# TensorE issues the convolution's second half ahead of the transposes of beta*h, and VectorE does the whole variance ahead of the embeddings' low halves

## The chip, the cores and the metric

The kernel runs on one core of one Trainium2 chip. Its engines are TensorE (PE; PEld is its weight load), VectorE (DVE), ScalarE (ACT) and GpSimd (POOL); SyncE (SP) issues DMAs. Each engine works through its own instructions in order, and semaphores order the engines against each other. The metric is the time of one execution in microseconds (us). The 423.87 us of the kernel before is the median of three runs.

## The reference

For each of 16 sequences of 1024 tokens (arrays of 1024 features) the reference computes three stages:

```python
h = tanh(concat(wte[x], wte[shift1(x)], ..., wte[shift15(x)]) @ w1 + b1) @ w2 + b2
h = h + attn(layernorm(h))          # autocorrelation, top 6 lags, softmax, shifted sum
h = h + layernorm(h) @ W.T + bias + sum_e w_e * (layernorm(h) @ A_e.T) @ Bf_e.T
```

The embeddings of 16 shifted tokens times w1 are a causal convolution over the tokens with 16 taps (64 channels in, 64 out). For these inputs the autocorrelation's largest lag is zero by a wide margin, so attention returns its input: the second line scales the centred h. The kernel decides this at the end from a certificate (cert, verdict, flag) and holds a general branch that is not entered here. Both layer norms then need only the variance of a row of h @ w2 + b2, which is a quadratic form in the 64 values after tanh, and the whole tail is one product per 128 tokens: out = a * ([h, beta*h] @ [w2c; G]) + mean with a few rank-one terms, where a = 1 + 1/std, beta is the second norm's 1/std, and G holds w2c times the weights of the last stage.

## The kernel before

Work is cut into 16 sequences, and each sequence into eight tiles of 128 tokens. A function `step` on each engine does one round: the front of sequence a (gathered embeddings to h), the middle of sequence b = a - 1 (variance, beta, factors) and the back of sequence c = a - 2 (the eight output tiles). Eighteen rounds, numbered 0 to 17, run: 0 to 3 are written out (0 has only the front, 1 the front and the middle), 4 to 15 stand in a hardware loop of two rounds per pass on TensorE, DVE, ACT and SP (4 to 13 on GpSimd, whose rounds 14 and 15 are written out), and 16 and 17 are written out without a front. The order within a round is written by hand for each engine; nothing plans it.

Products with fp32 accuracy use pairs of a high and a low half (`_hi`, `_lo`, `et_hl`, `et_hh`): three products per output half, and 12 per half of the convolution.

**TensorE, one round** (lines 1126 to 1182). The output tiles go in pairs: `even_tile(q)` (six products, L1050), `four_rank_terms(q)` (four small products, L1076, which finish the even tile and open the odd one), `odd_tile(q)` (six products). In order: even tile 0 and its four-rank terms; `transpose_h` (L1101) and `moments_of(0)` (L1113); `transpose_rows` (L1091) of the gathered embeddings; odd tile; `moments_of(1)`; tile pair 1; `conv_half(0)` (L987, L990); tile pair 2; four transposes of beta*h, `bh_row`, a part of u_rows (L1167), which wait for u_ready; four transposes of x_row (L1173), which wait for x_ready; `conv_half(1)`; tile pair 3. An even tile waits until the last even tile's banks were evicted, the four-rank terms until the last odd tile's were. Even tile 0 waits for the high and low halves of u and for xT as well. `conv_half(0)` waits for et_lo, et_top and et_back, `conv_half(hh)` for the eviction of the half before it (shifts_added).

**DVE, one round** (lines 793 to 859). `tile_out(i)` (L670) evicts half of output tile i; ACT's `tile_out` (L494) does the other half. In order: tile 0; `variance(0)` (L767 to L772, for four tiles, waits for h_row from ACT and moments_of(0)); `keep_et_lo` (L748, two subtractions); tile 1; `variance(1)`; var (L806, var_ready); `keep_et_top` (L753, the copy et_hh that the convolution reads); tiles 2 and 3; the certificate (L818 to L823); the low halves of h (L826, L827); `add_shifts(0)` (L758); tile 4; `scale_h` (L781, beta*h, signals u_ready; L783 to L790 fill x_row, signal x_ready); tile 5; low halves of u's second part (L851); `add_shifts(1)`; tiles 6 and 7.

**GpSimd, one round** (lines 419 to 450): an index copy; four of the eight gathers for the next sequence (L402); a wait for var; seven small steps (L430 to L442: var_eps, a power, a, a squared, var2, var2_eps, a power that gives beta); a copy of h (L446); the other four gathers.

**ACT, one round** (lines 525 to 575): tile 0; h_row (L530); the high halves of the embeddings (L504); tile 1; `keep_et_back` (L510); tiles 2 and 3; the high halves of h (L547 to L549); `keep_odd(0)` (L517); tile 4; `take_tanh(0)` (L522); tile 5; high halves of u's second part (L566, after L1167); xT (L568, after L1173); `keep_odd(1)`; `take_tanh(1)`; tiles 6 and 7.

In round 1 DVE also makes the weights' halves, and SP spreads eight rows of `extra` with DMAs that the first four-rank terms of round 2 wait for.

Of the kernel before, what the change touches and what calls it, by code (L numbers as in the profile page):

```python
# [67 lines left out]
def tower_kernel(nc, ids, wte, w1, b1, w2, b2, wT, bias, aT, bfT, coeffs, scales,  # L68
                 ident, dft, idft, acf, lags, out, force_general=False):
    ctx = ExitStack()  # L70
    with ctx:
# [213 lines left out]
        def in_step(k, g, u):  # L285

            return isinstance(g, int) and 2 * g + u == k
# [105 lines left out]
        @block.gpsimd  # L393
        def _(pool):
            def gather(s, p, uses):

                ge(pool, et_done, uses)
                pool.tensor_copy(idx_now[p][:, :], ids_sb[:, bass.ds(NT * s, NT)]).then_inc(idx_ready, 1)
                wait_alone(pool, idx_ready, s + 1, pool_passed)

            def gather_rows(p, i):
                pool.indirect_dma_start(  # L402
                    gathered[p][:, i, :], None, wte,
                    bass.IndirectOffsetOnAxis(ap=idx_now[p][:, i:i + 1].bitcast(U32), axis=0),
                ).then_inc(rows_gathered[p], 16)

            pool.wait_ge(ids_in, 16)
            gather(0, 0, 0)
            for i in range(NT):
                gather_rows(0, i)  # L410
            pool.memset(x_row[:, :, :, :].bitcast(F32), 0.0)
            pool.memset(minus_half[:, :], -0.5)
            pool.memset(g_ones[:, :], 1.0)
            pool.memset(cert_max[:, :], -3.0e38)
            pool.memset(h_row[:, :, E:E + 1], 2.0).then_inc(zeros_set, 1)
            pool.wait_ge(zeros_set, 1)
            pool.memset(x_row[:, :, :, 0:2].bitcast(F32), 1.0).then_inc(zeros_set, 1)

            def step(g, u, front, mid, back, last=False):
                a, b = 2 * g + u, 2 * g + u - 1  # L420
                more = front and not last
                if more:

                    gather(a + 1, 1 - u, a)
                    for i in range(NT // 2):
                        gather_rows(1 - u, i)
                if mid:
                    pb = 1 - u
                    wait_alone(pool, var_ready, b + 1, pool_passed)
                    pool.tensor_scalar(var_eps[:, :], var[:, :], EPS, None, ALU.add).then_inc(scal_step, 1)  # L430
                    wait_alone(pool, scal_step, 7 * b + 1, pool_passed)
                    pool.tensor_tensor(inv_std[:, :], var_eps[:, :], minus_half[:, :], ALU.pow).then_inc(scal_step, 1)  # L432
                    wait_alone(pool, scal_step, 7 * b + 2, pool_passed)
                    pool.tensor_scalar(a_sb[pb][:, :], inv_std[:, :], 1.0, None, ALU.add).then_inc(scal_step, 1)
                    wait_alone(pool, scal_step, 7 * b + 3, pool_passed)
                    pool.tensor_tensor(a_sq[:, :], a_sb[pb][:, :], a_sb[pb][:, :], ALU.mult).then_inc(scal_step, 1)
                    wait_alone(pool, scal_step, 7 * b + 4, pool_passed)
                    pool.tensor_tensor(var2[:, :], a_sq[:, :], var[:, :], ALU.mult).then_inc(scal_step, 1)
                    wait_alone(pool, scal_step, 7 * b + 5, pool_passed)
                    pool.tensor_scalar(var2_eps[:, :], var2[:, :], EPS, None, ALU.add).then_inc(scal_step, 1)  # L440
                    wait_alone(pool, scal_step, 7 * b + 6, pool_passed)
                    pool.tensor_tensor(beta[:, :], var2_eps[:, :], minus_half[:, :], ALU.pow).then_inc(scal_step, 1)  # L442
                    if in_step(1, g, u):
                        pool.wait_ge(g_done, 1)
                    pool.wait_ge(h_ready, b + 1)
                    pool.tensor_copy(h_all[:, bass.ds(NT * E * b, NT * E)].rearrange("p (i e) -> p i e", i=NT),  # L446
                                     h_row[:, :, 0:E]).then_inc(h_saved, 1)
                if more:
                    for i in range(NT // 2, NT):
                        gather_rows(1 - u, i)  # L450

            for k in range(FIRST):
                step(k // 2, k % 2, True, k >= 1, k >= 2)
            with pool.Fori(FIRST // 2, NSEQ // 2 - 1) as g:
                step(g, 0, True, True, True)
                step(g, 1, True, True, True)
            for k in range(NSEQ - 2, NSEQ + 2):
                step(k // 2, k % 2, k < NSEQ, k <= NSEQ, True, last=k == NSEQ - 1)


            pool.wait_ge(v_dve, 1)
            pool.partition_all_reduce(verdict[:, 4:5], verdict[:, 3:4], P, bass.bass_isa.ReduceOp.max).then_inc(v_pool, 1)

            pool.wait_ge(flag_set, 1)
            need = pool.value_load(flag[0:1, 0:1], min_val=0, max_val=1)
            with pool.If(need != 0):
                with pool.Fori(0, NSEQ * NT) as t:
                    for n in range(2):

                        pool.wait_ge(g_dve, 10 * t + (2, 7)[n])  # L470
                        pool.tensor_tensor(g_row[:, 4 * n + 1:4 * n + 2], g_row[:, 4 * n:4 * n + 1],
                                           minus_half[:, 0:1], ALU.pow).then_inc(g_pool, 1)
# [3 lines left out]
        def _(act):  # L476
# [20 lines left out]
            def step(g, u, front, mid, back):  # L497
# [62 lines left out]
                    tile_out(c, u, 5)  # L560
                if back and not front:
                    tile_out(c, u, 6)
                if mid:
                    act.wait_ge(ut_done, b + 1)
                    for odd_tiles in range(2):
                        nc.scalar.copy(tiles_of(u_hi[pb][E:P, :], odd_tiles), pair_bank(sum_ps, odd_tiles)).then_inc(hi_kept, 1)  # L566
                    act.wait_ge(xt_done, b + 1)
                    nc.scalar.copy(xT[pb][:, :], et_ps[:, :]).then_inc(xt_kept, 1)  # L568
                if front:
                    keep_odd(1)  # L570
                if front:
                    take_tanh(1)
                if back and front:
# [39 lines left out]
        def _(dve):  # L613
# [121 lines left out]
            def step(g, u, front, mid, back):  # L735
# [58 lines left out]
                    tile_out(c, u, 0)  # L794
                if mid and not in_step(1, g, u):
                    variance(0)
                if front:
                    keep_et_lo()
                if back:
                    tile_out(c, u, 1)  # L800
# [2 lines left out]
                if mid:  # L803
                    variance(1)
                    dve.wait_ge(quad_ready, 2 * b + 2)
                    nc.vector.tensor_scalar(var[:, :], quad[:, :], last_moments[:, 0:1], None, ALU.add).then_inc(var_ready, 1)  # L806
                if front:
                    keep_et_top()
                if in_step(0, g, u):
# [27 lines left out]
                    g_lo_half()  # L837
                if back:
                    tile_out(c, u, 4)
                if mid and not in_step(1, g, u):  # L840
                    scale_h()
                if not front and not mid:
                    give_verdict()
                if back:
                    tile_out(c, u, 5)
                if back and not front:
                    tile_out(c, u, 6)
                if mid:
                    for odd_tiles in range(2):
                        dve.wait_ge(hi_kept, 2 * b + odd_tiles + 1)  # L850
                        nc.vector.tensor_tensor(tiles_of(u_lo[pb][E:P, :], odd_tiles), pair_bank(sum_ps, odd_tiles),  # L851
                                                tiles_of(u_hi[pb][E:P, :], odd_tiles).bitcast(F32), ALU.subtract).then_inc(lo_kept, 1)
                if in_step(0, g, u):
                    keep_xa()
                if front:
                    add_shifts(1)
                if back and front:
                    tile_out(c, u, 6)
                if back:
# [101 lines left out]
        def _(pe):  # L961
# [78 lines left out]
            def step(g, u, front, mid, back):  # L1040
# [120 lines left out]
                if back and not front:  # L1161
                    even_tile(3)
                    four_rank_terms(3)
                if mid:
                    pe.wait_ge(u_ready, b + 1)
                    for j in range(NT // 2):
                        last = tr(sum_ps[:, P * j:P * (j + 1)], bh_row[:, 2 * j:2 * j + 2, :].rearrange("p i e -> p (i e)"),  # L1167
                                  ident_sb[:, :])
                    last.then_inc(ut_done, 1)
                    pe.wait_ge(x_ready, b + 1)  # L1170
                    ge(pe, et_lo_kept, 2 * (a + front))
                    for q in range(NT // 2):
                        last = tr(et_ps[:, P * q:P * (q + 1)],  # L1173
                                  x_row[:, 2 * q:2 * q + 2, :, :].bitcast(F32).rearrange("p i d x -> p (i d x)"), ident_sb[:, :])
                    last.then_inc(xt_done, 1)
                if front:
                    conv_half(1)
                if back and front:
                    even_tile(3)
                    four_rank_terms(3)  # L1180
# [136 lines left out]
```

## Time and profile before

| what | us |
|---|---|
| median of 3 runs | 423.87 (423.7 to 424.0) |
| the profiled execution, own time | 423.58 |
| its span, first to last instruction | 421.4 |
| TensorE busy | 393.4 |
| DVE busy | 281.5 |
| ACT busy | 243.2 |
| GpSimd busy | 228.7 |

The profile is of one execution. A span is the time from the first to the last instruction; the profiled execution's own time is 2.2 us more. Matmuls overlap in the pipeline, so that the starts of successive ones tell their rate, and their recorded ends do not. "Idle before" is the time in which an engine had nothing running ahead of an instruction, with the instruction that ended it. The granted clock is the share of TensorE's full clock of 2.4 GHz in a stretch of time.

### The profile page before, as it was taken

Reading aid. Unit: us, or ns where it says so; the run is one execution under the profiler, and the core shown is the slowest. Engines: PE = TensorE matmul, PEld = TensorE weight load, DVE = VectorE, ACT = ScalarE, POOL = GpSimd, SP = SyncE. Lnnn points to the kernel's source line nnn. Section 1 sums busy time; section 2 is a strip of 40 time slices with the busy share of each in tenths; the row PEclk is TensorE's granted clock in tenths of the full one; section 3 lists DMA queues with packets and bytes.
Section 4 is the critical chain, followed back from the end, with each engine's and each line's share of the span. In section 5 each row is a group of like instructions: output and inputs, shape, how many; then the busy total and the mean of one; then the engine's idle time right before and its main releaser. Section 6 shows DMA issues by size and latency. Waiting matters only on the chain.

```text
span 421.4 us, 6537 instructions
## 1 busy us (share of the span) xinstructions
PE 393.4 (93%) x1918; PEld 282.5 (67%) x1918; DVE 281.5 (67%) x606; ACT 243.2 (58%) x359; POOL 228.7 (54%) x283
## 2 busy tenths in 40 slices
PE   2799989999999999999999999999999999999793
PEld 2674367777767776767767677777677677777461
DVE  3615868676767768585867776785858586776642
ACT  3214057675756666575667566666657576765532
POOL 5760874747474847557474748385656745222100
PEclk9999999999999999999999999999999999999897
DMA  5587015364553645654636455455456363545465
GB/s 103 162 269 310 1 33 199 124 256 165 207 214 139 236 165 202 218 202 158 265 115 239 181 192 213 136 220 197 199 194 229 126 266 143 220 178 201 198 271 233
DMA packets 27684, 79.86 MB, mean 190 GB/s; under 512 B 6186, under 2 KB 7482, under 8 KB 27668
## 3 DMA queue, kind: packets, MB, share of 16 engines
q1 hardware_dynamic: 23572, 75.46, 46.6%
q0 software_dynamic: 4096, 4.20, 4.7%
q8 instruction: 8, 0.13, 0.1%
q14 instruction: 8, 0.07, 0.0%
HBM read 12.40 MB, written 67.12 MB: 189 GB/s over the span
## 4 chain that ended last, share of the span: by engine, by line
PE 57%; POOL 14%; DVE 14%; issue 7%; ACT 3%; DMA 2%; POOLq 1%; SPq 1%; DVEq 0%; ACTq 0%
PE o_ps L1050 26%; PE conv_ps L987 9%; PE conv_ps L990 5%; PE o_ps L1076 5%; POOL beta L442 5%; POOL inv_std L432 4%; PE o_ps L1021 3%; DVE et_hl L748 3%; DVE u_rows L781 3%; DVE obuf L670 3%; PE sum_ps L1167 2%; PE et_ps L1173 2%; DVE prod L767 2%; POOL gathered L402 2%; ACT u_rows L530 2%
## 5 line engine op out<-in xcount | busy, mean ns | idle before, releaser
L402 POOL DMA_INDIRECT gathered<-in_wte,idx_now x128 | 128.0, 1000 | 44.1 <-issue 34.3
L494 ACT ACTIVATE obuf<-o_ps,mean_sb,a_sb 128x512 f32<-128x512 f32 x128 | 99.7, 779 | 83.8 <-PE o_ps L1076 52.9
L670 DVE TENSOR_SCALAR obuf<-o_ps,a_sb,mean_sb 128x512 f32<-128x512 f32 x128 | 102.2, 807 | 45.2 <-PE o_ps L1076 30.7
L1050 PE MATMUL o_ps<-w_hi,u_hi 128*128 128x512 f32 x256 | 109.4, 427 | 2.8 <-DVE obuf L670 1.9
L1050 PE MATMUL o_ps<-w_hi,u_lo 128*128 128x512 f32 x256 | 101.8, 398 | 0.0
L1050 PE MATMUL o_ps<-w_lo,u_hi 128*128 128x512 f32 x256 | 101.6, 397 | 0.0
L987 PE MATMUL conv_ps<-et_hl,shift_hi 128*128 128x512 f32 (+1 forms) x264 | 69.8, 407 | 1.0 <-DVE hT L758 0.5
L1050 PEld LDWEIGHTS o_ps<-w_hi,u_hi 128*128 128x128 f32 x256 | 48.2, 188 | 23.7 <-issue 15.7
L430 POOL TENSOR_SCALAR var_eps<-var 128x8 f32<-128x8 f32 x16 | 7.9, 493 | 101.0 <-DVE var L806 89.0
L987 PEld LDWEIGHTS conv_ps<-et_hl,shift_hi 128*128 128x128 f32 x264 | 49.8, 197 | 11.8 <-DVE hT L758 0.8
L1050 PEld LDWEIGHTS o_ps<-w_lo,u_hi 128*128 128x128 f32 x256 | 48.4, 189 | 11.6
L1050 PEld LDWEIGHTS o_ps<-w_hi,u_lo 128*128 128x128 f32 x256 | 48.5, 190 | 8.0
L758 DVE TENSOR_TENSOR hT<-conv_ps,odd 64x512 f32<-64x512 f32 x32 | 21.9, 683 | 38.4 <-ACT odd L517 38.0
L517 ACT COPY odd<-conv_ps 64x512 f32<-64x512 f32 (+1 forms) x32 | 18.7, 584 | 37.2 <-PE conv_ps L990 37.2
L990 PE MATMUL conv_ps<-et_hh,shift_lo 128*128 128x512 f32 (+1 forms) x132 | 36.8, 401 | 0.0
L1076 PE MATMUL o_ps<-extra,xT 8*128 8x512 f32 x256 | 32.7, 498 | 1.6 <-DMA extra<-extra 0.5
L442 POOL TENSOR_TENSOR beta<-var_eps,minus_half 128x8 f32<-128x8 f32 x16 | 32.3, 2021 | 2.3 <-POOL var_eps L440 1.8
L522 ACT ACTIVATE hT<-hT,b_col 64x512 f32<-64x512 f32 x32 | 22.9, 715 | 13.5 <-DVE hT L758 13.5
L1076 PEld LDWEIGHTS o_ps<-extra,xT 8*128 8x128 f32 x256 | 12.7, 183 | 26.0 <-issue 25.0
L990 PEld LDWEIGHTS conv_ps<-et_hh,shift_lo 128*128 128x128 f32 x132 | 25.7, 197 | 5.8
L432 POOL TENSOR_TENSOR inv_std<-var_eps,minus_half 128x8 f32<-128x8 f32 x16 | 27.2, 1700 | 2.3 <-POOL var_eps L430 1.8
L748 DVE TENSOR_TENSOR et_hl<-et_ps,et_hl 64x512 fp32r<-64x512 f32 x32 | 22.1, 689 | 5.5 <-ACT et_hl L504 4.5
(132 smaller groups left out, 448.9 us busy)
## 6 DMA issues: line engine op xcount, KB each, us to landing
out<-obuf SPq DMA_DIRECT2D x63, 1024.0 KB, 4.1
h_all<-in_wT SPq DMA_DIRECT2D x4, 1024.0 KB, 10.0
gathered<-in_wte,idx_now POOLq DMA_INDIRECT x128
aT_sb<-in_aT SPq DMA_DIRECT2D x1, 1024.0 KB, 5.6
bfT_sb<-in_bfT SPq DMA_DIRECT2D x1, 1024.0 KB, 13.5
obuf<-in_w SPq DMA_DIRECT2D x2, 256.0 KB, 4.5
extra<-xbar_twice SPq DMA_DIRECT2D x1, 512.0 KB, 3.8
out<-obuf SPq DMA_DIRECT2D x1, 512.0 KB, 3.9
```

Of the source, the lines that this page charges most:

```text
L402: pool.indirect_dma_start(gathered[p][:, i, :], None, wte, bass.IndirectOffsetOnAxis(ap=idx_now[p][:, i:i + 1].bitcast(U32), axis=0),).the ...
L432: pool.tensor_tensor(inv_std[:, :], var_eps[:, :], minus_half[:, :], ALU.pow).then_inc(scal_step, 1)
L442: pool.tensor_tensor(beta[:, :], var2_eps[:, :], minus_half[:, :], ALU.pow).then_inc(scal_step, 1)
L494: nc.scalar.activation(obuf[:, q, i % 2, 0:512], o_ps[:, 2 * (i % 2), :], ACT.Identity, bias=mean_sb[pc][:, i:i + 1], scale=a_sb[pc][:, i: ...
L522: nc.scalar.activation(hT[u][rows, 0:HALF], hT[u][rows, 0:HALF], ACT.Tanh, bias=b1_col[rows, 0:1]).then_inc(tanh_done, 1)
L670: nc.vector.tensor_scalar(obuf[:, q, i % 2, 512:L], o_ps[:, 2 * (i % 2) + 1, :], a_sb[pc][:, i:i + 1], mean_sb[pc][:, i:i + 1], ALU.mult, ...
L748: nc.vector.tensor_tensor(lo, pair_bank(et_ps, odd_tiles), hi.bitcast(F32), ALU.subtract).then_inc(et_lo_kept, 1)
L758: nc.vector.tensor_tensor(hT[u][E * hh:E * hh + E, 0:HALF], conv_ps[0:E, :], odd[0:E, cols], ALU.add).then_inc(shifts_added, 1)
L987: mm(conv_ps[:, 0:width], shift_hi[:, 2 * m:2 * m + 2, :], et_hl[u][:, col - 2 * m:col - 2 * m + width], start=(m == 0), stop=False)
L990: last = mm(conv_ps[:, 0:width], shift_lo[:, 2 * m:2 * m + 2, :], et_hh[u][:, col - 2 * m:col - 2 * m + width], start=False, stop=(m == J ...
L1050: last = mm(o_ps[:, 2 * (i % 2) + n, :], lhsT, rhs[:, 512 * n:512 * (n + 1)], start=(i % 2 == 0 and f == 0), stop=(i % 2 == 1 and f == len ...
L1076: ins = mm(o_ps[:, k, :], xT[u][rows, P * q:P * (q + 1)], extra[0][rows, 512 * (k % 2):512 * (k % 2 + 1)], start=(k >= 2), stop=(k < 2))
```

## The change

Five orders are altered; no instruction is added or taken away.

- TensorE: `conv_half(1)` comes ahead of the transposes of beta*h and x_row, in all rounds with a front.
- DVE: in rounds with a front and a back (2 to 15), `keep_et_lo` comes behind `variance(1)` and var, ahead of `keep_et_top`. In rounds 0 and 1 it stays.
- DVE: tile 5 (and `give_verdict`, in the last round) comes ahead of `scale_h`, and `add_shifts(1)` ahead of the low halves of u's second part.
- ACT: `keep_odd(1)` comes ahead of the high halves of u's second part and xT.
- GpSimd: three gathers ahead of the wait for var and five behind beta, instead of four and four.

```diff
@@ gpsimd @@
-                    for i in range(NT // 2):
+                    for i in range(3):
                         gather_rows(1 - u, i)
...
-                    for i in range(NT // 2, NT):
+                    for i in range(3, NT):
                         gather_rows(1 - u, i)
@@ scalar @@
+                if front:
+                    keep_odd(1)
                 if mid:
                     act.wait_ge(ut_done, b + 1)
...
                     nc.scalar.copy(xT[pb][:, :], et_ps[:, :]).then_inc(xt_kept, 1)
-                if front:
-                    keep_odd(1)
@@ vector @@
                 if mid and not in_step(1, g, u):
                     variance(0)
-                if front:
+                if front and (not back or in_step(1, g, u)):
                     keep_et_lo()
                 if back:
                     tile_out(c, u, 1)
...
                     nc.vector.tensor_scalar(var[:, :], quad[:, :], last_moments[:, 0:1], None, ALU.add).then_inc(var_ready, 1)
+                if front and back:
+                    keep_et_lo()
                 if front:
                     keep_et_top()
...
                 if back:
                     tile_out(c, u, 4)
+                if not front and not mid:
+                    give_verdict()
+                if back:
+                    tile_out(c, u, 5)
                 if mid and not in_step(1, g, u):
                     scale_h()
-                if not front and not mid:
-                    give_verdict()
-                if back:
-                    tile_out(c, u, 5)
                 if back and not front:
                     tile_out(c, u, 6)
+                if front:
+                    add_shifts(1)
                 if mid:
                     for odd_tiles in range(2):
...
-                if front:
-                    add_shifts(1)
                 if back and front:
                     tile_out(c, u, 6)
@@ tensor @@
+                if front:
+                    conv_half(1)
                 if mid:
                     pe.wait_ge(u_ready, b + 1)
...
                     last.then_inc(xt_done, 1)
-                if front:
-                    conv_half(1)
                 if back and front:
                     even_tile(3)
```

## Rows read from the trace of the kernel before

**Rows 1.** Waits of the whole execution: engine, line, releaser, us in total, times, longest.
```profile
PEld sum_ps L1167 <- DVE u_rows L781: 10.7, 14, 0.9
PEld et_ps L1173 <- issue: 2.5, 12, 0.2
```
**Rows 2.** Chain that ended last, in one loop round: start us, us, what.
```profile
234.41 1.09 DVE u_rows L781
```
**Rows 3.** Timeline, TensorE, first transposes of h: start us, us, line, operation, idle before.
```profile
62.37 0.66 PE L1101 MATMUL sum_ps<-ident_sb,hT 128*128 128x128 f32 x4
...
107.02 0.66 PE L1101 MATMUL sum_ps<-ident_sb,hT 128*128 128x128 f32 x4
...
336.67 0.66 PE L1101 MATMUL sum_ps<-ident_sb,hT 128*128 128x128 f32 x4
...
381.48 0.66 PE L1101 MATMUL sum_ps<-ident_sb,hT 128*128 128x128 f32 x4
```
**Rows 4.** Timeline, TensorE, one loop round.
```profile
211.76 0.39 PE L1050 MATMUL o_ps<-w_lo,u_hi 128*128 128x512 f32 x1
212.65 0.66 PE L1167 MATMUL sum_ps<-ident_sb,u_rows 128*128 128x128 f32 x4 [0.50 <-DVE u_rows L781]
...
219.98 0.39 PE L1050 MATMUL o_ps<-w_hi,u_hi 128*128 128x512 f32 x1
...
226.75 0.51 PE L1076 MATMUL o_ps<-extra,xT 8*128 8x512 f32 x4
...
228.69 2.02 PE L987 MATMUL conv_ps<-et_hl,shift_hi 128*128 128x512 f32 x8
230.54 1.09 PE L990 MATMUL conv_ps<-et_hh,shift_lo 128*128 128x512 f32 x4
```
**Rows 5.** Timeline, DVE, the same round.
```profile
224.35 1.41 DVE L748 TENSOR_TENSOR et_hl<-et_ps,et_hl 64x512 fp32r<-64x512 f32 x2
225.79 0.81 DVE L670 TENSOR_SCALAR obuf<-o_ps,a_sb,mean_sb 128x512 f32<-128x512 f32 x1
226.52 0.42 DVE L767 TENSOR_TENSOR prod<-sum_ps,u_rows 128x260 f32<-128x260 f32 x1
...
227.56 0.23 DVE L806 TENSOR_SCALAR var<-quad,last_moments 128x8 f32<-128x8 f32 x1
227.71 0.68 DVE L753 CAST et_hh<-et_hl 64x1024 fp32r<-64x1024 f32 x1
```
**Rows 6.** Timeline, ACT, the same round.
```profile
224.91 0.78 ACT L494 ACTIVATE obuf<-o_ps,mean_sb,a_sb 128x512 f32<-128x512 f32 x1 [0.22 <-PE o_ps L1050]
```
**Rows 7.** Timeline, POOL, last gather behind beta.
```profile
216.38 0.95 POOL L402 DMA_INDIRECT gathered<-in_wte,idx_now  x1 [0.30 <-issue]
```
**Rows 8.** Timeline, TensorE, rounds 1 and 2.
```profile
55.20 0.60 PE L1167 MATMUL sum_ps<-ident_sb,u_rows 128*128 128x128 f32 x4
...
56.75 2.12 PE L987 MATMUL conv_ps<-et_hl,shift_hi 128*128 128x512 f32 x8 [0.52 <-DVE hT L758]
...
61.94 0.50 PE L1076 MATMUL o_ps<-extra,xT 8*128 8x512 f32 x4 [0.54 <-DMA extra<-extra]
```
**Rows 9.** Timeline, DVE, round 1.
```profile
58.09 1.41 DVE L851 TENSOR_TENSOR u_lo<-sum_ps,u_hi 64x512 fp32r<-64x512 f32 x2
```
**Rows 10.** Timeline, ACT, round 1.
```profile
59.83 0.58 ACT L517 COPY odd<-conv_ps 64x511 f32<-64x511 f32 x1 [0.55 <-PE conv_ps L990]
```
**Rows 11.** Timeline, TensorE, round 16.
```profile
393.19 0.72 PE L1050 MATMUL o_ps<-w_hi,u_hi 128*128 128x512 f32 x1 [1.88 <-DVE obuf L670]
```
**Rows 12.** Stretches: us, busy PE PEld DVE ACT POOL, granted clock, DMA share, GB/s.
```profile
394.00:395.00 1.00, 1.00 (x4) 0.72 (x4) 0.91 (x3) 0.00 (x0) 0.00 (x0) 0.50 0.00 0
```
**Rows 13.** Timeline, POOL, round 1.
```profile
42.56 2.06 POOL L432 TENSOR_TENSOR inv_std<-var_eps,minus_half 128x8 f32<-128x8 f32 x1
```
**Rows 14.** Timeline, DVE, rounds 1 and 16.
```profile
43.87 0.69 DVE L697 CAST u_hi<-w2c 1x1024 fp32r<-1x1024 f32 x1
...
391.19 1.00 DVE L827 TENSOR_TENSOR u_lo<-hT 64x512 fp32r<-64x512 f32 x1
```

More of the change, by code:

```diff
@@ L839, in step @@
                     tile_out(c, u, 4)
-                if mid and not in_step(1, g, u):
-                    scale_h()
                 if not front and not mid:
@@ L845, in step @@
                     tile_out(c, u, 5)
+                if mid and not in_step(1, g, u):
+                    scale_h()
                 if back and not front:
                     tile_out(c, u, 6)
+                if front:
+                    add_shifts(1)
                 if mid:
```

## The prediction

> **What bounds the kernel now.** Read the waits first [rows 1]: in 14 of the 16 rounds that transpose beta*h, the weight load of L1167 sat idle for DVE's product u_rows (L781), 10.7 us in all, and in 12 rounds that of L1173 for 2.5 us more behind the small x_row instructions that follow the product. Then the chain [rows 2]: the product at 234.41 ends in front of the transposes, and it is itself late because GpSimd's seven steps from var to beta begin only at var (L806, 227.56, [rows 5]). The starts of L1101 give the length of a round [rows 3]. Rounds 4 to 13, in the loop, take 336.67 - 107.02 = 229.65 us, 22.97 each. Rounds 2, 3, 14 and 15, written out, take 44.65 + 44.81 = 89.46, or 22.37: there GpSimd's chain is shorter and the wait almost gone. So TensorE is the bound, with holes, and 14 rounds decide. I sum against the profiled execution, 423.58 us (span 421.4), which lies 0.3 below the median of the runs.
>
> **TensorE's order.** Times below count from the start of an even tile's first product (219.98 in [rows 4]) as 0.
> - In the loop L1167 starts 0.89 behind the last product (211.76 to 212.65). A product follows another after 0.23 when nothing is awaited, so the wait costs about 0.65. With the convolution's second half (12 products, 2.8 us, as long as the first half) put into that hole, the product u_rows has 2.8 us more. It is due at 18, and DVE delivers it at about 17, also after tile 5's eviction (0.8) has been put ahead of it. The wait goes: -0.65.
> - The 0.21 in front of L1173 [rows 1] goes for the same reason, bar about 0.05 that any change of operands costs: -0.15.
> - The four-rank terms of tile pair 1 start at 226.75, behind tile 1's eviction on DVE, which ends at 226.60 [rows 4, 5]. That eviction now comes ahead of the low halves and is over at 5.8, so this wait goes: -0.1 to -0.2, I take 0.15.
> - Without another wait a loop round would be 22.97 - 0.95 = 22.0.
>
> **DVE's order, and the wait that takes over.** In the old order nothing on DVE is idle between 224.35 and 228.39 [rows 5]: low halves (1.44), tile 1's eviction (0.73), the second half of the variance (1.04), var (0.15), and the copy et_hh (L753), done at 8.41. The convolution's first half starts at 228.69, or 8.71, its weights 0.22 earlier; it needs that copy and is only just not kept waiting. In the new order the eviction of tile 1 is the next thing behind the first half of the variance, and it can't start before the odd tile's products are done: ScalarE's half of it starts at 224.91, 4.93, with 0.22 of idle time for L1050 in front [rows 6]. So DVE stands still for about 0.6, from 4.35 to 4.95, and the same work comes out later: eviction 4.95, variance 5.68, var 6.72 (0.86 earlier than before), low halves 6.87, copy 8.31 to 8.99. TensorE now arrives at 8.6. It starts the convolution at about 9.05, 0.45 late, and as the first weights are no longer loaded ahead the eight products take about 0.1 more than 230.54 - 228.69 [rows 4]: the stalled half at the start does so, below. A change of order among transposes and convolution gives some 0.05 back. So 0.5 of the 0.95 return: **a round is 22.5**. Bounds for this new wait: 0.3 (the copy's tail not awaited in full) to 0.75 (load and product one after the other).
> - That var is 0.86 earlier buys nothing. Beta would be there at 13.5, while the product waits behind tile 5's eviction until 16.3. The part of the change that hurries the variance is thus a cost without a return here.
> - GpSimd has one gather fewer ahead of var and one more behind beta. A gather with its gap is 1.25 [rows 7]; with the chain 0.86 earlier, the last one ends about 0.4 later than 217.33, against transposes of its rows at 222.9. Cover 5 us less the landing; cost nothing.
> - ScalarE takes keep_odd(1) ahead of the high halves. Its queue from there (0.58 + 1.19 + 0.59 + 0.72 + 0.78, estimates from the forms of these rows and the same copies) ends at 22.3, when the next even tile wants tile 6 evicted. Cover about zero: 0 to 0.1 per round, I take 0 and keep 0.1 for the range.
>
> **The sum over rounds.** Ten loop rounds: 10 x (22.5 - 22.97) = -4.7. The four written-out rounds had little to lose, and they get the new wait too: 4 x 22.5 - 89.46 = +0.5. Together -4.2.
>
> **The start pays.** Round 1 has no output tiles. There the convolution's second half waits for add_shifts(0) on DVE and starts at 56.75 [rows 8]; the transposes now ahead of it fill that hole. Moved behind it, they start at about 59.65. ScalarE first copies the odd half (59.83, 0.58, [rows 10]), then the two high halves at 60.45 and 61.05, done 61.65; DVE's second subtraction, half of the 1.41 for two [rows 9], is done at about 62.5. It was done at 59.50. Then round 2's first even tile starts at about 62.8, its four-rank terms 1.5 later, 64.3. Before, these started at 61.94 and were waiting for a DMA [rows 8], so about 2.4 us of the 3 are not covered: **+2.4**. Bounds: 1.9 (all latencies at their shortest) to 2.8.
> The end: in round 16 the scaling comes one eviction (0.8) later, in front of transposes that lie behind an even tile held until 393.19 [rows 11], some 2 us of cover. Nothing.
>
> Total: 423.58 - 4.2 + 2.4 = 421.8; put against the median, **422.1**.
>
> **The rivals.**
> 1. *The clock falls in the start.* TensorE would have two holes, some 1.5 us ahead of 56.75 (the transposes that filled it began at 55.20, [rows 8]) and about 2 us ahead of the even tile. In the old trace a hole of 1.88 was followed by 0.50 of the clock, the lower of its two levels (1.2 of 2.4 GHz) [rows 11, 12]; the 0.9 in front of L1167 in each loop round [rows 1] left the clock alone. An even tile with its four-rank terms then takes 3.5 instead of 1.9, so +1.6: 423.7. The hole is as long as the one that cost, but the work ahead of it is other work: 16%.
> 2. *The start is covered* by something that I count twice (DVE's subtraction starting on the first high half, an earlier convolution): without the 2.4, 419.7. Against it stand the four handovers that I could lay end to end: 8%.
> 3. *Slower: et_hh's copy meets GpSimd's power.* With var earlier, inv_std (L432) runs from about 7.6 to 9.3, and the copy L753 from 8.3, within it. GpSimd does hold up DVE in this trace: L827 beside the copy of h took 1.00 where its neighbours take 0.7 [rows 14]. Those 0.3 in L753 goes straight into the wait for the convolution: 14 x 0.3 = +4.2, 426.3. From 0.12 per round on (1.7 / 14) the gain is gone. Against it: the cast L697 ran from 43.87, wholly inside the power of 42.56 to 44.62, in 0.69, its usual length, and it was the power that was long [rows 13, 14]. 10%. The Trainium skill, "SBUF — State Buffer", section "Who interferes with whom", states the hard form: a DVE copy in a two-port mode and a GpSimd instruction exclude each other for the whole instruction, whichever comes second waiting. By that rule L753 would stand until 9.3 and end at 10.0, 1.0 more in each round, near 436. The cast inside the power says that a power does not hold the port while it computes.
> 4. *No new wait*, the copy in time for the convolution: 14 rounds of 22.0 give -11.2 and +2.4, near 415. It would need DVE not to wait for the odd tile, which the semaphore does not allow: 3%.
> 5. *The wait is larger by a little*, with ScalarE's 0.1 on top: rounds of 22.6 to 22.7, 423.2 to 424.9. 11%.
> The forecast itself, 421.0 to 423.2, has 52%.
>
> **How the numbers follow.** A measurement of this kernel tells about 0.2% (0.85 us) from no change, so faster is below 423.0 and slower above 424.7. Faster: 0.47 of the forecast, the covered start and no wait, 0.58. Same: the rest of the forecast, the clock, most of case 5, 0.28. Slower: the port and the tail of case 5, 0.14. The range goes from 419.3 to 424.6: it leaves out cases 3 and 4 and the tail of 5, some 17%.
>
> **What would show it.** In the trace after: L1167 with no idle time for u_rows in the loop; L987 of the first half idle for DVE's et_hh (L753) by about half a microsecond in each of rounds 2 to 15; L1101 to L1101 near 22.5 in loop and written-out rounds alike; DVE idle about 0.6 ahead of tile 1's eviction; L806 near 7 after the even tile's start; the first L1101 of round 2 near 64.8 instead of 62.37. Wrong would be: rounds of 22.0, with no wait for L753; the start where it was; L753 longer than 0.7.

## The result, and the profile after

The kernel after takes 426.39 us (median of 10 runs, 424.81 to 426.8), the one before 423.61 on the same chip (10 runs, 422.08 to 424.37): a ratio of 1.0068, 95% interval 1.0049 to 1.0087. It is slower by 0.7%, clear of the noise, and outside the predicted range. The profiled execution of after took 426.47 us, its span 424.3 (before: 423.58 and 421.4).

The first transposes of h in each round (L1101 before, L1103 after) show where the 2.9 us of span come from; "round 1 begins" and the like below mean their start. Timeline of the kernel after, TensorE, rounds 1, 2, 4 and 16:

```profile
37.55 0.60 PE L1103 MATMUL sum_ps<-ident_sb,hT 128*128 128x128 f32 x4
...
68.19 1.11 PE L1103 MATMUL sum_ps<-ident_sb,hT 128*128 128x128 f32 x4
...
114.42 0.66 PE L1103 MATMUL sum_ps<-ident_sb,hT 128*128 128x128 f32 x4
...
385.13 0.66 PE L1103 MATMUL sum_ps<-ident_sb,hT 128*128 128x128 f32 x4
```

Round 1's come at 34.82 in before. Beside [rows 3]:

| stretch | before | after | difference |
|---|---|---|---|
| start to round 1 | 34.82 | 37.55 | +2.73 |
| round 1 to 2 | 27.55 | 30.64 | +3.09 |
| rounds 2 to 16 (14 spacings) | 319.11 | 316.94 | -2.17 |
| round 16 to the end | 39.92 | 39.17 | -0.75 |
| span | 421.4 | 424.3 | +2.9 |

So the rounds gained, and the two first stretches lost more than that. (The last rounds hold code that e1 and e2 below share with after. They took 39.73 and 39.65 us there, so that most of the -0.75 is this execution's and not the change's.)

**The rounds.** The waits of the kernel after, over the whole execution (engine, line, releaser: us in total, times, longest):

```profile
PEld conv_ps L989 <- DVE et_hh L753: 9.6, 12, 0.8
...
PE conv_ps L989 <- DVE et_hh L753: 4.9, 13, 0.5
...
PE o_ps L1052 <- DVE u_lo L855: 2.2, 1, 2.2
PEld o_ps L1052 <- ACT obuf L494: 2.1, 12, 0.2
...
PE mix_ps L1190 <- DVE obuf L683: 1.9, 1, 1.9
```

The 10.7 us for u_rows of [rows 1] are gone; in their place the convolution waits for et_hh, 4.9 us on TensorE itself. One loop round, timeline of TensorE in the kernel after (before: [rows 4]):

```profile
202.67 0.39 PE L1052 MATMUL o_ps<-w_hi,u_hi 128*128 128x512 f32 x1
...
211.05 0.39 PE L1052 MATMUL o_ps<-w_lo,u_hi 128*128 128x512 f32 x1
211.80 2.11 PE L989 MATMUL conv_ps<-et_hl,shift_hi 128*128 128x512 f32 x8 [0.36 <-DVE et_hh L753]
...
219.95 1.10 PE L992 MATMUL conv_ps<-et_hh,shift_lo 128*128 128x512 f32 x4
220.90 0.60 PE L1171 MATMUL sum_ps<-ident_sb,u_rows 128*128 128x128 f32 x4
221.33 0.60 PE L1177 MATMUL et_ps<-ident_sb,x_row 128*128 128x128 f32 x4
```

Timeline of DVE, then of GpSimd (POOL), of the kernel after in the same round (before: [rows 5]):

```profile
207.59 0.81 DVE L670 TENSOR_SCALAR obuf<-o_ps,a_sb,mean_sb 128x512 f32<-128x512 f32 x1 [0.46 <-PE o_ps L1052]
...
209.36 0.23 DVE L806 TENSOR_SCALAR var<-quad,last_moments 128x8 f32<-128x8 f32 x1
209.62 1.41 DVE L748 TENSOR_TENSOR et_hl<-et_ps,et_hl 64x512 fp32r<-64x512 f32 x2
211.06 0.69 DVE L753 CAST et_hh<-et_hl 64x1024 fp32r<-64x1024 f32 x1
...
219.04 0.68 DVE L781 TENSOR_TENSOR u_rows<-u_rows,beta 128x512 f32<-128x512 f32 x1
```
```profile
210.22 1.68 POOL L432 TENSOR_TENSOR inv_std<-var_eps,minus_half 128x8 f32<-128x8 f32 x1 [0.18 <-POOL var_eps L430]
```

Counted from the even tile (202.67): tile 1's eviction at 4.92, var at 6.69, the copy et_hh from 8.39 to 9.08, the convolution at 9.13, where the products before it (211.05, and 0.23 for one) would have let it start at 8.61. The product u_rows is done at 219.72, and its transposes start at 220.90 straight behind the convolution. A round is 22.55 (rounds 3 to 14: 22.53 to 22.58; round 15: 22.73).

**Round 0.** The first loss stands in a stretch that the prediction never looked at. Timeline of TensorE in round 0, in the kernel before and then in the kernel after:

```profile
29.88 1.11 PE L990 MATMUL conv_ps<-et_hh,shift_lo 128*128 128x512 f32 x4
30.82 0.28 PE L1188 MATMUL mix_ps<-ident_sb,obuf 65*128 65x65 f32 x2
30.94 0.61 PE L1091 MATMUL et_ps<-ident_sb,gathered 128*128 128x128 f32 x4
31.38 3.60 PE L1021 MATMUL o_ps<-h_all,obuf 128*65 128x512 f32 x8
34.82 0.60 PE L1101 MATMUL sum_ps<-ident_sb,hT 128*128 128x128 f32 x4
```
```profile
28.80 1.08 PE L992 MATMUL conv_ps<-et_hh,shift_lo 128*128 128x512 f32 x4
31.80 0.35 PE L1190 MATMUL mix_ps<-ident_sb,obuf 65*128 65x65 f32 x2 [1.91 <-DVE obuf L683]
31.98 0.61 PE L1093 MATMUL et_ps<-ident_sb,gathered 128*128 128x128 f32 x4
32.42 5.29 PE L1023 MATMUL o_ps<-h_all,obuf 128*65 128x512 f32 x8
```

and what DVE does there, before and after:

```profile
28.24 0.42 DVE L683 COPY obuf<-sum_ps 65x256 f32<-65x256 f32 x1 [2.09 <-PE sum_ps L1011]
31.63 0.68 DVE L758 TENSOR_TENSOR hT<-conv_ps,odd 64x512 f32<-64x512 f32 x1 [2.98 <-ACT odd L517]
```
```profile
30.54 0.68 DVE L758 TENSOR_TENSOR hT<-conv_ps,odd 64x512 f32<-64x512 f32 x1 [5.53 <-ACT odd L517]
31.25 0.16 DVE L681 TENSOR_TENSOR er_w<-obuf 128x2 f32<-128x2 f32 x1
31.33 0.41 DVE L683 COPY obuf<-sum_ps 65x256 f32<-65x256 f32 x1
```

In round 0, and in it alone, DVE runs `keep_xa` (L681, L683), a copy for the setup of the weights. The diff moves `add_shifts(1)` past it. `add_shifts(1)` waits for the convolution's second half and ScalarE; `keep_xa` waits for a product (L1013 in after) that was done at 27.1, and now its copy stands behind `add_shifts(1)` until 31.33. TensorE's next step (L1190) waits 1.91 us for the copy, where before it followed the convolution at once: 3.00 behind the start of L992's group, against 0.94. (That the convolution itself came 1.08 earlier, 28.80 against 29.88, is a difference of the executions: with the old order of round 0, round 1 begins between 33.62 and 35.04 in the profiles below and before.)

**Round 1 and the clock.** Timeline of TensorE in the kernel after (before: [rows 8]), then three stretches of the same kernel (us, busy PE PEld DVE ACT POOL, granted clock, DMA share, GB/s):

```profile
59.49 2.12 PE L989 MATMUL conv_ps<-et_hl,shift_hi 128*128 128x512 f32 x8 [1.39 <-DVE hT L758]
...
62.39 0.60 PE L1171 MATMUL sum_ps<-ident_sb,u_rows 128*128 128x128 f32 x4
...
65.58 0.47 PE L1052 MATMUL o_ps<-w_hi,u_hi 128*128 128x512 f32 x1 [2.15 <-DVE u_lo L855]
```
```profile
32.00:34.00 2.00, 2.00 (x9) 0.84 (x9) 0.48 (x2) 0.00 (x0) 0.00 (x0) 0.65 1.02 396
34.00:36.00 2.00, 2.00 (x4) 0.66 (x3) 0.00 (x0) 0.00 (x0) 0.00 (x0) 0.50 1.03 416
...
67.00:68.00 1.00, 1.00 (x6) 0.29 (x4) 0.00 (x0) 0.00 (x0) 0.00 (x0) 0.50 0.11 31
```

The even tile of round 2 is held 2.15 us for u_lo. Behind this hole and behind the one of round 0 the granted clock is 0.50, 1.2 GHz of 2.4, for over 3 us: the eight products of L1023 take 5.13 (to 37.55) instead of 3.44.

### The profile page after: what moved, and what is told of

Read it like the earlier page. It is cut to its first block, busy times and chain, and to the rows that moved or that the text cites. A ratio compares the mean times of both kernels' runs of the same rounds, so it can differ in the third digit from the quotient of the medians.

```text
span 424.3 us, 6537 instructions
## 1 busy us (share of the span) xinstructions
PE 393.6 (93%) x1918; PEld 282.2 (67%) x1918; DVE 282.7 (67%) x606; ACT 243.4 (57%) x359; POOL 213.7 (50%) x283
## 4 chain that ended last, share of the span: by engine, by line
PE 79%; DVE 10%; issue 5%; POOL 2%; ACT 1%; DMA 1%; DVEq 0%
PE o_ps L1052 36%; PE conv_ps L989 15%; PE conv_ps L992 7%; PE o_ps L1078 5%; PE o_ps L1023 4%; DVE et_hl L748 2%; PE sum_ps L1103 2%; DVE et_hh L753 2%; PE mix_ps L1115 2%; PE et_ps L1093 2%; POOL gathered L402 2%; PE sum_ps L1171 2%; PE et_ps L1177 2%; DVE prod L767 1%; DVE obuf L670 1%
## 5 line engine op out<-in xcount | busy, mean ns | idle before, releaser
L402 POOL DMA_INDIRECT gathered<-in_wte,idx_now x128 | 125.3, 979 | 44.1 <-issue 34.4
L494 ACT ACTIVATE obuf<-o_ps,mean_sb,a_sb 128x512 f32<-128x512 f32 x128 | 99.7, 779 | 80.0 <-PE o_ps L1078 52.2
L430 POOL TENSOR_SCALAR var_eps<-var 128x8 f32<-128x8 f32 x16 | 4.2, 264 | 116.9 <-DVE var L806 116.9
L992 PE MATMUL conv_ps<-et_hh,shift_lo 128*128 128x512 f32 (+1 forms) x132 | 36.0, 394 | 0.0
L442 POOL TENSOR_TENSOR beta<-var_eps,minus_half 128x8 f32<-128x8 f32 x16 | 28.1, 1756 | 2.3 <-POOL var_eps L440 1.8
L992 PEld LDWEIGHTS conv_ps<-et_hh,shift_lo 128*128 128x128 f32 x132 | 25.1, 193 | 5.7
```

Source lines behind the costliest of these rows:

```text
L402: pool.indirect_dma_start(gathered[p][:, i, :], None, wte, bass.IndirectOffsetOnAxis(ap=idx_now[p][:, i:i + 1].bitcast(U32), axis=0),).the ...
L494: nc.scalar.activation(obuf[:, q, i % 2, 0:512], o_ps[:, 2 * (i % 2), :], ACT.Identity, bias=mean_sb[pc][:, i:i + 1], scale=a_sb[pc][:, i: ...
L992: last = mm(conv_ps[:, 0:width], shift_lo[:, 2 * m:2 * m + 2, :], et_hh[u][:, col - 2 * m:col - 2 * m + width], start=False, stop=(m == J ...
```

## The experiments

The theory after the result: two stretches written for one round each (rounds 0 and 1) cost about 3 us apiece, each by a hole (TensorE idle) and a fall of the clock to its half behind it; the rounds gain what the prediction said. The rival: the rounds gained less because the new order of TensorE or GpSimd's power is at fault, and the start's difference is one execution's. The runs of e1 to e4 stand against the kernel before at 422.42 us on their chip (23 runs), those of e5, e7 and e8 at 423.78 (17 runs). By its ratio the whole change stands at 1.0068 x 422.42 = 425.3 on the first of these scales.

**Round 0 alone undone (e1).**

```diff
+                if in_step(0, g, u):
+                    keep_xa()
                 if front:
                     add_shifts(1)
...
-                if in_step(0, g, u):
-                    keep_xa()
```

> The changed kernel, with one line moved: in round 0 DVE does keep_xa (L681, L683) ahead of add_shifts(1) again, as before the change. Theory: a good part of the loss arises in round 0, where the product of A waits behind add_shifts(1), TensorE stands for 1.9 us at the transposes of xa and then runs at half its clock for some 3.4 us (another 1.7). Then the hole at these transposes vanishes and the first weight products are at full rate: 2 to 3.7 us faster than the changed kernel, 422.7 to 424.4. Rival: the stretch waits for the weights' DMAs in any case, and the hole only moves to the first weight product: within 0.5 us of 426.4.

422.27 us (420.34 to 422.56), ratio 0.9982 (0.9964 to 1.0). Round 1 begins at 34.22 again; round 1 to 2 is 30.02. One call moved back takes 425.3 - 422.27 = 3.0 us away, as the theory said, and the hole at L1190 is gone. In this execution the hole ahead of round 2 is as long as in after, and the clock behind it is whole. Timeline of TensorE, and one stretch, of this kernel:

```profile
62.23 0.47 PE L1052 MATMUL o_ps<-w_hi,u_hi 128*128 128x512 f32 x1 [2.15 <-DVE u_lo L857]
```
```profile
62.00:66.00 4.00, 3.77 (x24) 2.95 (x25) 1.17 (x3) 1.81 (x4) 0.94 (x1) 1.00 0.10 21
```

**Round 1 alone in the old order (e2).** On TensorE, and in the same manner `add_shifts(1)` on DVE and `keep_odd(1)` on ScalarE:

```diff
-                if front:
+                if front and not in_step(1, g, u):
                     conv_half(1)
                 if mid:
...
+                if in_step(1, g, u):
+                    conv_half(1)
```

> The changed kernel, with round 1 in the old order on TensorE, ScalarE and DVE (transposes of beta*h and x_row ahead of the convolution's second half, high and low halves ahead of keep_odd(1) and add_shifts(1)); rounds 2 to 15 keep the new order. Theory: the chain that I laid end to end in the prediction costs 2.4 to 2.8 us at the first even tile of round 2, and the half clock that follows its hole 1.5 to 2 more: 422.0 to 424.0 us, with the first four-rank terms of round 2 waiting for the DMA of extra again. Rival: that stretch waits for the DMA anyway, which comes late with round 0's delay, and only the clock's part is given back: 424.4 to 426.0.

422.48 us (422.19 to 422.76), ratio 0.9999 (0.9985 to 1.0013). Round 1 to 2 is 27.76 (before 27.55), and the four-rank terms of round 2 wait 0.75 for the DMA of extra again, as expected; 425.3 - 422.48 = 2.8 us are gained, less than the theory's sum of hole and clock. Round 0 still has its hole (1.91), here without a fall of the clock, and round 1 begins at 36.55.

**Both (e3).** The two edits above in one kernel, the core of it on DVE:

```diff
+                if in_step(0, g, u):
+                    keep_xa()
-                if front:
+                if front and not in_step(1, g, u):
                     add_shifts(1)
...
```

> Both of the last two edits on the changed kernel: rounds 0 and 1 in the old order, rounds 2 to 15 as changed. Theory: the start is then that of the kernel before and only the rounds differ, 14 of about 22.5 against 319.1 in all: 3.5 to 4.5 us faster than the kernel before, 419 to 420.2. Rival: the rounds are shorter only because the late start left other engines ahead of TensorE (gathers, evictions); with the old start they are no shorter than before, 422.5 to 424.

419.32 us (418.34 to 419.73), ratio 0.9924 (0.9902 to 0.9947). The span is 416.5; round 1 begins at 34.30, round 1 to 2 is 27.75, and the 14 rounds take 316.01. So round 0 is worth 422.48 - 419.32 = 3.2 and round 1 422.27 - 419.32 = 3.0. Together 6.1, against 6.0 by the whole change (425.3 - 419.32): the two add up, and the rest of the change is a gain of 3.1, a little less than the 3.5 to 4.5 expected. In the three profiled executions, where the clock did not fall behind these two holes, the stretches by themselves differ by 36.55 - 34.30 = 2.25 (with the old order this start varies by 1.4 among the profiles) and 30.02 - 27.75 = 2.27. The rest of the 3.5 us between the spans (420.0, 420.0 and 416.5) lies behind round 16, 39.65 and 39.73 against 38.44: there the clock fell in e1 and e2, not in e3.

How much of the 3.2 and 3.0 of the medians is the clock can't be read from one profile each, but the mean granted clock of every run tells a part. The profiles without a fall while TensorE worked have a mean of 0.995 or 0.996 (e3, e4, e7), those with one 0.991 to 0.993 (before, e1, e2, e5, e8), that of after with three 0.985. All six runs of e3 are at 0.995 or 0.996. Four of e1's twelve are at 0.996 or 0.997, with a median of 420.61, 1.3 above e3; the other eight, at 0.989 to 0.992, have 422.49. So of the 3.0 for round 1 some 1.3 remains where the clock is whole, and some 1.7 goes with falls that two runs of three had. That 1.3 is less than the 2.27 of the stretches is not explained; the runs are few and spread over 0.7 (e1) and 1.4 (e3). All twelve runs of e2 are at 0.989 to 0.993, so the 3.2 for round 0 holds about one fall as well. Behind which hole a fall came, only a profile shows.

**The variance put back (e4).** e3 with the low halves where they were:

```diff
-                if front and (not back or in_step(1, g, u)):
+                if front:
                     keep_et_lo()
...
-                if front and back:
-                    keep_et_lo()
```

> As the last, and DVE's low halves of the embeddings (L748) back ahead of tile 1 and the second half of the variance in all rounds; the new order of TensorE, of tile 5 and of the copies remains. Theory: the early variance buys nothing and its price is the wait of the convolution's first half for et_hh, 0.45 to 0.5 a round; without it rounds are 22.0 to 22.1, 14 times 0.45 = 6.3 faster than the last kernel, 412.7 to 414.5. Rival: with var 0.9 later, beta and the product u_rows come too late for the transposes behind the convolution, and a wait there takes back what is won: rounds of 22.4 to 22.6, within 1 us of the last kernel.

412.44 us (411.05 to 414.35), ratio 0.9768 (0.974 to 0.9796): faster than both kernels, by a little more than expected. The rounds are 22.01 to 22.19, 309.26 for the 14, so that the early variance costs (316.01 - 309.26) / 14 = 0.48 a round. Timeline of DVE and of TensorE in this kernel (the even tile began at 214.13):

```profile
221.74 0.23 DVE L808 TENSOR_SCALAR var<-quad,last_moments 128x8 f32<-128x8 f32 x1
221.88 0.68 DVE L755 CAST et_hh<-et_hl 64x1024 fp32r<-64x1024 f32 x1
```
```profile
222.62 0.39 PE L1054 MATMUL o_ps<-w_lo,u_hi 128*128 128x512 f32 x1
222.85 2.02 PE L991 MATMUL conv_ps<-et_hl,shift_hi 128*128 128x512 f32 x8
```

The copy ends 8.43 behind the even tile instead of 9.08, and the convolution follows the products after 0.23. Var is at 7.61 instead of 6.69, and nobody misses it.

**The variance alone (e5).** The kernel before with the low halves behind var in rounds 2 to 15, and nothing else of the change:

```diff
-                if front:
+                if front and (not back or in_step(1, g, u)):
                     keep_et_lo()
...
+                if front and back:
+                    keep_et_lo()
                 if front:
                     keep_et_top()
```

> The kernel before with one part of the change alone: in rounds 2 to 15 DVE's low halves of the embeddings (L748) come behind the second half of the variance and var. Theory: var 0.86 earlier brings the product u_rows forward to about 15.4 after the even tile's start, so that the wait at the transposes of beta*h shrinks from 0.65 to about 0.1, and the wait of the convolution's first half for et_hh, 0.45 to 0.5, comes in its place: rounds of 22.65 to 22.75 everywhere, 1 to 2 us faster than the kernel before (0.995 to 0.998). Rival: both waits stand one behind the other (23.2 or more a round), slower by 3 us or more.

423.54 us (422.69 to 425.77), ratio 1.0006 (0.9987 to 1.0026). The rounds are 22.84 to 22.89, 320.22 in all against 319.11: between the two expectations. Timeline of TensorE and DVE, and waits, of this kernel:

```profile
212.07 0.39 PE L1052 MATMUL o_ps<-w_lo,u_hi 128*128 128x512 f32 x1
212.38 0.66 PE L1169 MATMUL sum_ps<-ident_sb,u_rows 128*128 128x128 f32 x4
213.01 0.65 PE L1175 MATMUL et_ps<-ident_sb,x_row 128*128 128x128 f32 x4
```
```profile
211.64 0.68 DVE L781 TENSOR_TENSOR u_rows<-u_rows,beta 128x512 f32<-128x512 f32 x1
```
```profile
PEld conv_ps L989 <- DVE et_hh L753: 9.7, 12, 0.8
...
PE conv_ps L989 <- DVE et_hh L753: 5.0, 13, 0.6
PEld sum_ps L1169 <- DVE u_rows L781: 4.9, 14, 0.4
```

In the old order of TensorE the wait for u_rows shrinks: the transposes come 0.31 behind the last product, not 0.89 [rows 4]. But u_rows is hardly there sooner. Counted from the even tile, these transposes start at 15.53 to 15.55 in the loop rounds, against 15.56 to 15.69 before, and the last product ahead of them at 15.23, against 14.68 to 14.81: TensorE comes later, by the new wait for et_hh. The product u_rows itself begins later than before (14.80 against 14.43, behind tile 4's eviction) and takes 0.68 instead of 1.08, as it no longer runs beside GpSimd's copy of h (see rival 3 below). The transposes of x_row still come 0.63 behind those of u_rows (0.43 in after). A loop round gains 0.1, a written-out one, which had no wait to lose, loses 0.5. I had expected the product to come earlier and the x_row wait to go as well.

**The gathers (e7).** e4 with four and four gathers again.

```diff
-                    for i in range(3):
+                    for i in range(NT // 2):
...
-                    for i in range(3, NT):
+                    for i in range(NT // 2, NT):
```

> The kernel with both starts and the variance in the old order (the fastest so far), with the gathers split four and four again. Theory: GpSimd has about 5 us of cover, the split costs and gives nothing: within 0.8 us of that kernel, rounds of 22.07 as there. Rival: with the shorter rounds the fourth gather ahead of var holds up beta: rounds 0.2 or more longer, 2.8 us.

413.34 us (411.69 to 414.08), ratio 0.9754 (0.9727 to 0.9781), the 14 rounds 309.34: the split does nothing that these runs can tell.

**The hole of round 16 (e8).** e4 with tile 4 of that round ahead of the high and low halves of h, on ScalarE and on DVE:

```diff
+                if back and not front:
+                    tile_out(c, u, 4)
                 if mid:
...
-                if back:
+                if back and front:
                     tile_out(c, u, 4)
```

> The same fastest kernel, with tile 4 in round 16 ahead of the high and low halves of h on ScalarE and DVE, which takes away the hole of 1.88 us ahead of the even tile there. Theory: a hole in TensorE costs its own length, and in some executions a half-rate stretch behind it too, where the granted clock falls: 1.7 to 3.5 us faster than that kernel, 409 to 410.7 beside its 412.4, and no 0.5 of the clock in round 16. Rival: the next wait, for the low halves of u ahead of the last round's first even tile, takes over, and less than 0.8 us is won.

412.91 us (412.38 to 414.98), ratio 0.9753 (0.9724 to 0.9783): nothing gained over e7 and e4, against the theory, though the wait that took over is not the rival's. The hole moved one tile on, behind the eviction of tile 5, which on DVE still follows the low halves. All six runs are at a mean clock of 0.987 to 0.991, while seven of the twelve of e4 and e7 are at 0.995 or more; whether the move gains something where the clock stays whole is not shown. Timeline of TensorE, and one stretch, of this kernel:

```profile
385.41 0.51 PE L1084 MATMUL o_ps<-extra,xT 8*128 8x512 f32 x4 [2.06 <-DVE obuf L674]
```
```profile
387.00:388.00 1.00, 1.00 (x5) 0.81 (x4) 0.71 (x2) 0.97 (x2) 0.00 (x0) 0.50 1.00 397
```

## Why the prediction was wrong, point by point

- **TensorE's order: right.** The waits for u_rows and x_row are gone. Without the new wait a round was forecast at 22.0; e4, which is that case, has 22.07. (The written-out rounds of before were put down to a shorter chain of GpSimd; the product itself is 0.4 shorter there as well, see rival 3.)
- **The wait that takes over: right, in place and size.** The convolution was to start at 9.05 behind the even tile and started at 9.13; DVE's idle time ahead of tile 1's eviction is 0.46 (0.6 forecast), var at 6.69 (6.72), the copy at 8.39 (8.31). A round of 22.5 was forecast, 22.55 measured; e4 shows the price by itself, 0.48.
- **That an early var buys nothing: right** (e4 gives it up and loses nothing). In the old order of TensorE it gains 0.1 a loop round and loses 0.5 a written-out one (e5).
- **GpSimd's split costs nothing: right** (e7).
- **The sum over rounds: short by 1.1.** -4.2 was forecast; e3, without a fall of the clock, has 316.01 - 319.11 = -3.1. 0.05 in each of 14 rounds makes 0.7, and the first and the last (22.73 in e3) a further 0.4. ScalarE's queue, taken at 0 with a bound of 0.1, shows among the waits, 0.17 in each of 12 weight loads (L494). E4 has the same wait, and its loop rounds too are 0.07 above their forecast, but how much of it reaches a round was not measured by itself.
- **"The start pays": right for round 1.** +2.4 forecast, 2.27 measured in the profiles (e1 against e3), though only about 1.3 in the medians of the runs with a whole clock. Round 2's first transposes of h were expected near 64.8 and came at 68.19: 2.73 of that is round 0's, 0.6 the clock's.
- **The step that failed: the same term leaves out round 0.** "The start pays" reckons with round 1 alone ("Round 1 has no output tiles") and puts round 0 at nothing, without a reason. But the diff's `if front` holds for round 0 too, and there `add_shifts(1)` was moved past `keep_xa`, which stands unchanged between its old place and its new one. In round 1 the queues that moved steps pass were laid end to end; in round 0 they were not followed. It costs 3.2 us (e2 against e3), more than the whole gain that was forecast (1.8). Without it (e1) the ratio is 0.9982, which makes 423.1 on the scale where 422.1 was forecast: inside the range.
- **Rival 1, the clock, came, and not only in the start.** It was priced at 1.6 for round 1: in the profiled execution round 1 to 2 is 30.64 where e1 has 30.02 without a fall, and round 2 to 3 is 23.65 for 22.73, so 0.6 + 0.9 = 1.5. Round 0's new hole brought another, 5.13 - 3.44 = 1.7. With 16% it was weighed too low: a hole of 2 us had been seen to cost, the change was forecast to make one, and eight of the ten runs of after are at a mean clock of 0.984 to 0.988, below every profile with a single fall.
- **Rival 3, GpSimd's power: refuted.** The copy L753 ran from 211.06 to 211.75, wholly inside the power of 210.22 to 211.90, and took 0.69; so it did in all of the rounds 2 to 15. By the Trainium skill, "SBUF — State Buffer", section "Who interferes with whom", a copy in a two-port mode would have waited for the power's end; no trace here agrees, and the measurement decides. (Whether L753 is in such a mode the profile doesn't say; it does 1024 elements a partition in the time in which the product u_rows does 512.) GpSimd's copy of h is another matter. Timeline of GpSimd in the kernel before:

```profile
234.34 0.60 POOL L446 COPY h_all<-u_rows 128x512 f32 x1
```

The product u_rows (L781) began 0.07 behind it at 234.41 [rows 2]. It took 1.08 in each of the ten loop rounds, always beside that copy, and 0.68 in the other six, with next to no overlap. In after it takes 0.68 in all, at 219.04 far from that copy (215.34 to 215.94). So 0.4 of the product's time in the loop of before goes with this overlap; that the copy held the product up wasn't tried by itself.
- **Rivals 2 and 4** didn't come; **5** in part (22.55, 22.73 at both ends).

Put together in spans, the forecast -1.8 misses +2.73 (round 0, the clock there included), +1.5 (the clock in rounds 1 and 2), +1.1 (rounds), -0.75 (the end, forecast at nothing, and by e1 and e2 mostly this execution's); that is 2.8, against 2.9 measured.

## What to carry to other kernels

A moved step passes different neighbours in each round in which it is issued: write out the queue of every written-out round, the first ones above all, and look for a call that only one of them has. A change of several orders is worth taking apart: here the change without the early variance and without its effect on rounds 0 and 1 (e4) gains 2.3%, and these two cost 3.0% (0.9768 to 1.0068). When a stall goes, ask what the next one waits for; the answer from the old trace's row times was good to 0.1 us. And the runs of one kernel can differ with the clock by as much as a change is worth (420.61 and 422.49 in e1), so one profile, or a median of few runs, has to be read beside the mean clock.

## What the runs showed of the hardware

- A hole of about 2 us in TensorE's work is followed by the half clock in one execution and not in another. The 2.15 ahead of round 2 was followed by 0.50 in after and by 1.00 in e1; the 1.91 of round 0 by 0.50 in after and by 1.00 in e2; the 1.88 in round 16 by 0.50 in before, after, e1, e2 and e5 and by 1.00 in e3, e4 and e7. The 1.39 ahead of the convolution in round 1 was followed by 1.00 in after and e1. Where the half clock came, it stood for over 3 us (in round 16 of after from 397.8 to 401.2), and two such stretches of after cost 1.5 and 1.7. In after, all three holes of about 2 us were followed by it, and the execution's mean clock was 0.985 against 0.991 in before, which has one. What decides it stays open.
- A DVE copy inside GpSimd's power takes its usual 0.69, and a DVE product beside GpSimd's copy of h takes 1.08 instead of 0.68 (above).
